# A graph layer's edge sums: two sorted lists of edges instead of one, and three rank chunks

## The chip, the cores and the metric

The kernel runs on one core of a Trainium2 chip. The metric is device time of one execution in microseconds (us). Durations in the rows are us in timelines and stretches; "mean ns" in groups is nanoseconds. The engines are PE (TensorE, matmuls; PEld is its load of weights), DVE (VectorE), ACT (ScalarE), POOL (GpSimd) and SP (SyncE, which issues transfers). Lines such as L1100 are lines of the kernel before.

## The reference

The model has 6250 nodes of 256 values, 200,000 edges with 128 values each, and several layers. The change touches only the first graph layer:

```
xn = _layernorm(x)
in_deg  = minimum(segment_sum(1, dst), 511);  out_deg = minimum(segment_sum(1, src), 511)
sum3d   = segment_sum(edge_attr @ W_sum + b_sum, src)
cent    = sigmoid(centralities @ W_cent + b_cent);  vor = sigmoid(voronoi @ W_vor + b_vor)
gnn     = xn + z_in[in_deg] + z_out[out_deg] + cent + vor + sum3d
x       = x + gnn + mix(xn)          # mix: linear attention over all nodes, W_qkv, W_out, gamma
```

Behind it follow a feed-forward layer on the upper half of the nodes, a second graph layer over dst, a second attention and a mixture of experts. None of these is touched.

## The kernel before

The nodes lie in 50 tiles of 125 nodes; R holds x and becomes the sum, 50 tiles of 125x256 in on-chip memory. The 200,000 edges lie as 128 rows of 1568 columns (the last ones padding). Sum3d is made by sorting: each edge gets a place in a list ordered by src's tile (a "block" of 125 nodes), its 128 values and its src number are written there, and then the list is read in windows of consecutive rows. For each window, VectorE makes a one-hot of node against row, TensorE multiplies rows by one-hot and so sums the rows by node, and VectorE adds the 128x125 result to the sums of the window's block. The program is a row of sections (`nc.Block()`), in each of which every engine has its own fixed list of instructions, kept in step by semaphores; no scheduler decides anything, and a section begins when all engines have ended the one before.

Section 1 loads the ids and counts the edges of each src block: VectorE takes 20 of the 50 blocks (`count_block`, L206), ScalarE's sign passes (L425) the rest. `sort_dve` and `sort_pe` turn the counts into the start of each block in the list and into tables for the windows: `win1_s` (first row), `win1_b` (block), `win1_base` (first node).

Section 2 I call the scatter's section. VectorE's `rank_chunk` gives the places of the edges of three chunks of columns, 192, 1024 and 352 (L677, L681, L686, L706). GpSimd scatters column by column, 1563 indirect transfers of 128 rows (L623), from a ring of three buffers that SyncE fills. VectorE meanwhile sorts the dst counts, splits the ids into two digits and makes one-hots of the digits (L649, L652), 131 groups for src and as many for dst; TensorE multiplies them (L918), which counts the degrees. The norm stage follows: per tile VectorE normalises x (L744), adds it to R (L746), makes the two arguments of the sigmoids (L748, two instructions) and adds the two sigmoids of the tile two back (L737, two instructions); ScalarE makes the sigmoids (L873) and copies TensorE's transposes of the normalised tile (L875) to XT. Then the attention, whose result VectorE adds to R in five-tile steps (L822 to L831, "the mix add").

Section 3 (the window section) does 248 windows of 1024 rows. SyncE loads them (L1046, 516 KB each, eight buffers), VectorE makes one-hots of 128x1000 (L1100) and adds (L1092), TensorE does eight matmuls a window (L1156; each is two records in the trace). GpSimd clears the sums (L1055) and, tile by tile, gathers the rows z_in[in_deg] and z_out[out_deg] (L1062) and adds both to R (L1069, L1071), over four slots of buffers. When the windows are done, ScalarE copies the sums tile by tile (L1142), TensorE multiplies by W_sum (L1169), and VectorE adds to R (L1126) and takes statistics (L1122).

What sets the order around the change is thus the text of each engine's part. VectorE makes the one-hot of window g ahead of the sum of window g-2:

```
windows(0)
with dve.Fori(1, NW1 // U) as i:
    windows(i)
```

Of the kernel before, what the change touches and what calls it, by code (L numbers as in the profile page):

```python
# [12 lines left out]
F32 = mybir.dt.float32  # L13
# [20 lines left out]
W1 = 1024  # L34
R1 = W1 // 128
W2 = 256
NW1 = -(-((E + NT * (W1 - 1)) // W1) // 8) * 8
# [54 lines left out]
def program(nc, a, out):  # L92
# [39 lines left out]
    rows_d = nc.dram_tensor("rows_by_src", (E + W1 + Q * EPAD, ED + 1), F32, kind="Internal").ap()  # L132
# [63 lines left out]
    def sort_dve(dve, ch, tools, hi, width, tab_b, tab_s, first2, signs, base=None):  # L196

        mask, cnt, tot, first, col, col_i, cum, row, win_f, ps, counted, summed = tools
        shift = width.bit_length() - 1
# [3 lines left out]
        def count_block(b, u):  # L203
            if not isinstance(b, int) or b >= 2:
                at(dve, block_counted, b - 1, passed["dve"])
            dve.tensor_scalar(mask[:, u * EC:(u + 1) * EC], hi[:], iota_f[:, bass.ds(b, 1)], 0.0,  # L206
                              ALU.is_equal, ALU.add, accum_out=cnt[:, bass.ds(b, 1)]).then_inc(block_counted, 1)
# [40 lines left out]
        ch.step(dve.tensor_scalar(tab_s[:], row[:, 0:nw], float(E), None, ALU.min))  # L248
# [48 lines left out]
    first_src = sbuf(s01, "first_src", [Q, NT])  # L297
    first_dst = sbuf(s01, "first_dst", [Q, NT])
# [5 lines left out]
    with ExitStack() as ctx:  # L304
# [36 lines left out]
        def _(sp):  # L341
# [40 lines left out]
        def _(dve):  # L382
# [14 lines left out]
            ch.step(dve.tensor_copy(pos_f[:, EF:EC], pad_pos[:]))  # L397
# [18 lines left out]
            sort_dve(dve, ch, src_tools, hi_src, W1, win1_b, win1_s, first_src, (sign_sums, signs_summed, SIGN_FROM), win1_base)  # L416

        @block.scalar
        def _(act):
            act.wait_ge(hi_ready, 1)  # L420

            for b in range(SIGN_FROM, NT + 1):
                if b >= SIGN_FROM + 2:
                    act.wait_ge(signs_summed, b - SIGN_FROM - 1)
                act.activation(signs[:, b % 2 * EC:(b % 2 + 1) * EC], hi_src[:], ACT.Sign, bias=above[:, b:b + 1],  # L425
# [3 lines left out]
        def _(pe):  # L429
            pe.wait_ge(falls_ready, 1)  # L430
            pe.matmul(ps[0:1, 3, 0:1], falls[:, 3:4], ones[:, 0:1], start=True, stop=True).then_inc(falls_summed, 1)
            sort_pe(pe, src_tools, NW1)
# [4 lines left out]

    def tiles(eng, body, ch=None, per=0, n=NT):

        body(0, 0, 0)  # L440
        body(1, 1, 0)
        with eng.Fori(1, n // 2) as i:
            if ch:
                ch.base -= per
                ch.enter(i, per)
            body(2 * i, 0, i)
            body(2 * i + 1, 1, i)
        if ch:
            ch.base += per
            ch.leave(n // 2 - 1)  # L450
# [13 lines left out]

    with s01, ExitStack() as ctx:
# [3 lines left out]
        w_qkv = sbuf(ctx, "w_qkv", [128, 2 * 768])  # L469
# [16 lines left out]
        kmax_t = sbuf(ctx, "kmax_t", [128, NT * 2])  # L486
# [17 lines left out]
                     XT[:, 0:NW2], XT[0:1, NW2:2 * NW2], win_f, pqkv, sem("d_counted"), sem("d_summed"))  # L504
        split = XT[:, 3 * EC:4 * EC]
        dst_signs = XT[:, 7 * EC:8 * EC].bitcast(BF16)
        dst_sums, dst_summed = sbuf(ctx, "dst_sums", [Q, 64]), sem("dst_summed")
# [4 lines left out]
        CHUNKS = ((0, 192), (192, 1216), (1216, EC))  # L512
        masks = XT[:, 6 * EC:6 * EC + 3 * 512].bitcast(BF16).rearrange("p (m c) -> p m c", m=3)
        chunk_sums, chunk_summed = sbuf(ctx, "chunk_sums", [Q, 2 * 64]), sem("chunk_summed")
# [5 lines left out]
        pos_dst, dst_mask = XT[:, 2 * EC:3 * EC].bitcast(I32), XT[:, 3 * EC:4 * EC].bitcast(BF16)  # L520
# [15 lines left out]
        o_ready, o_read, o_normed, r_raised = (sem(s) for s in ("o_ready", "o_read", "o_normed", "r_raised"))  # L536
        block = ctx.enter_context(nc.Block())
# [94 lines left out]
        def _(dve):  # L632
# [77 lines left out]
            for k in range(len(CHUNKS)):  # L710
                rank_chunk(k)
# [1782 lines left out]
```

## Time and profile before

| | us |
|---|---|
| median of three timed runs (lowest, highest) | 7172.75 (7168.64, 7175.04) |
| the profiled execution | 7176.11 |
| its span | 7174.3 |
| busy in the span: PE / PEld / DVE / ACT / POOL | 3621.6 / 2671.9 / 3357.0 / 780.5 / 3695.4 |
| TensorE's mean granted clock | 0.887 |

The page divides the span in 40 equal slices of 179 us; each digit is the busy share in tenths:

```profile
PE   0002111111111639699899666565655555554896
DVE  8942222222222994688843455455533333338423
ACT  8300000000000022200132200000000000003231
POOL 2767777777776000086011466666666666640353
```

The scatter is the stretch of sevens on POOL, slices 2 to 13. The nines on DVE behind it are the one-hots that are left over, then come the norms and the attention, and the 8 and 6 on POOL with the 9 9 on PE in slices 18 to 20 are the window section. What follows, from slice 20 on, is untouched. An engine with a low share over the whole span can still be the limit of a stretch, so the rows below go stretch by stretch.

### The profile page before, as it was taken

To read this page: it belongs to the slowest core of one execution; us is meant where nothing else is said; L and a number is where in the kernel's file an instruction comes from. 1 tells how busy PE (TensorE), PEld (TensorE's weight loads), DVE (VectorE), ACT (ScalarE), POOL (GpSimd) and SP (SyncE) were. 2 spreads that over 40 slices of the span, in tenths; PEclk is the share of its full clock that TensorE was granted. 3 is DMA by queue.
4 is the path that set the end of the run, shared out by engine and by line. 5 is a ranking of instruction groups with operands and counts; after the bars stand their busy time and mean duration, and the time that the engine had idled before them with its cause. 6 is when DMAs were issued, how large, how long until landed. Compare 5 with 4: busy or idle time off the path is not lost. (4 is left out here: it accounts for less than half of the span.)

```text
span 7174.3 us, 56574 instructions
## 1 busy us (share of the span) xinstructions
PE 3621.6 (50%) x15558; PEld 2671.9 (37%) x15558; DVE 3357.0 (47%) x6257; ACT 780.5 (11%) x1759; POOL 3695.4 (52%) x3884
## 2 busy tenths in 40 slices
PE   0002111111111639699899666565655555554896
PEld 0000000000000215499788443333444333434785
DVE  8942222222222994688843455455533333338423
ACT  8300000000000022200132200000000000003231
POOL 2767777777776000086011466666666666640353
PEclk9999999999999999899999877877777777765998
DMA  4323333333332000099500333333333333352124
GB/s 105 97 89 96 91 95 95 92 95 93 94 95 75 0 2 1 1 321 321 177 1 2 106 91 92 92 91 92 92 93 93 93 93 93 93 69 91 50 72 151
DMA packets 577688, 661.27 MB, mean 92 GB/s; under 512 B 214095, under 2 KB 447625, under 8 KB 577187
## 3 DMA queue, kind: packets, MB, share of 16 engines
q0 software_dynamic: 145440, 364.03, 17.6%
q1 hardware_dynamic: 366046, 286.87, 13.7%
q10 hardware_dynamic: 65956, 7.55, 0.7%
q8 instruction: 98, 1.61, 0.1%
q14 instruction: 148, 1.20, 0.1%
HBM read 518.73 MB, written 139.39 MB: 92 GB/s over the span
## 5 line engine op out<-in xcount | busy, mean ns | idle before, releaser
L1651 POOL DMA_INDIRECT rows<-projected_rows,pw_in x1664 | 1594.1, 958 | 862.0 <-issue 460.5
L623 POOL DMA_INDIRECT rows_by_src<-ring,pos_src x1563 | 1522.5, 974 | 618.4 <-issue 608.0
L1900 PE MATMUL pg<-rows,hot 128*125 128x256 f32 x3328 | 1114.7, 487 | 984.1 <-DVE hot L1740 760.6
L1900 PEld LDWEIGHTS pg<-rows,hot 128*125 128x125 f32 x3328 | 759.1, 240 | 1327.9 <-DVE hot L1740 890.1
L918 PE MATMUL pqkv<-hots 128*126 128x450 bf16 x1042 | 458.5, 595 | 1534.3 <-issue 1352.1
L1666 DVE TENSOR_TENSOR agg<-agg,pg 125x256 f32 x832 | 347.5, 418 | 1373.1 <-remote 981.3
L918 PEld LDWEIGHTS pqkv<-hots 128*126 128x126 bf16 x1042 | 193.4, 216 | 1800.2 <-issue 1466.5
L649 DVE TENSOR_TENSOR hots<-pctx,src_low 128x1800 bf16<-128x1800 f32 x131 | 264.8, 2022 | 978.8 <-remote 752.6
L1156 PE MATMUL pw<-hot,win 128*128 128x125 f32 x3968 | 454.8, 277 | 79.7 <-DVE hot L1100 78.6
L1156 PEld LDWEIGHTS pw<-hot,win 128*128 128x128 f32 x3968 | 449.1, 193 | 85.7 <-DVE hot L1100 79.0
L649 DVE TENSOR_TENSOR hots<-pctx,XT 128x1800 bf16<-128x1800 f32 x131 | 264.0, 2015 | 333.1 <-remote 278.5
L1740 DVE SCALAR_TENSOR_TENSOR hot<-pw_in,m_block_first,g_numbers 128x250 f32<-128x250 int32 x832 | 391.5, 471 | 34.3 <-issue 16.1
L1055 POOL MEMSET acc<- 128x6375 f32 x1 | 5.4, 5411 | 742.9 <-POOLq L104 742.9
L1100 DVE SCALAR_TENSOR_TENSOR hot<-win,win_base,iota_f 128x1000 f32<-128x1000 f32 x248 | 334.7, 1350 | 17.6 <-issue 9.4
L189 ACT ACT_TABLE_LOAD x3 | 3.8, 1283 | 2277.6 <-DMA degree_counts<-hots 2277.6
L255 PE MATMUL pqkv<-d_cnt,lower 128*128 128x50 f32 x2 | 0.7, 434 | 463.7 <-DVEq L219 463.7
L1299 POOL TENSOR_SCALAR agg<-agg,deg 125x256 f32<-125x256 f32 x50 | 46.7, 935 | 338.3 <-PE f_py L1507 338.3
L2407 PE MATMUL e_ph<-XT 128*128 128x256 f32 x896 | 204.6, 382 | 1.5 <-ACT XT L2369 0.8
L2315 POOL DMA_INDIRECT XT<-moe_rows,e_row_from x112 | 108.4, 968 | 185.5 <-SPq L2287 151.7
L2418 PE MATMUL e_py<-e_w,XT 128*128 x896 | 202.5, 379 | 0.0
L2323 POOL DMA_INDIRECT moe_results<-XT,e_row_to x112 | 120.4, 1075 | 159.1 <-DVE XT L2354 155.2
L2354 DVE TENSOR_TENSOR XT<-e_py,e_b 128x256 f32<-128x256 f32 x112 | 47.5, 425 | 325.9 <-PE e_py L2418 324.4
(431 smaller groups left out, 5762.8 us busy)
## 6 DMA issues: line engine op xcount, KB each, us to landing
win<-rows_by_src SPq DMA_DIRECT2D x248, 516.0 KB
ring<-in_edge_attr SPq DMA_DIRECT2D x142, 704.0 KB
rows<-projected_rows,pw_in POOLq DMA_INDIRECT x1664
rows_by_src<-ring,pos_src POOLq DMA_INDIRECT x1563
XT<-moe_results SPq DMA_DIRECT2D x25, 448.0 KB
e_w<-in_L_ffn_W SPq DMA_DIRECT2D x16, 512.0 KB
pw_in<-pairs_by_dst SPq DMA_DIRECT2D x432, 2.0 KB
pw_in<-pairs_by_dst ACTq DMA_DIRECT2D x400, 2.0 KB
```

What stands on the lines that cost most here:

```text
L623: pool.indirect_dma_start(rows_d, bass.IndirectOffsetOnAxis(ap=pos_src[:, c:c + 1].bitcast(U32), axis=0), ring4[:, n % RINGS, c - n * HC, ...
L649: dve.tensor_tensor(hots[:, o:o + width * LOW].rearrange("p (c n) -> p c n", c=width), numbers[:, 0:LOW].unsqueeze(1).to_broadcast([Q, wid ...
L918: mm = pe.matmul(pqkv[0:ABREAST * HI, which, 0:ABREAST * LOW], hots[:, o + LO + j * HI:o + LO + (j + ABREAST) * HI], hots[:, o + j * LOW:o ...
L1100: dve.scalar_tensor_tensor(out=hot[:, (s % 4) * R1 * P:(s % 4 + 1) * R1 * P].rearrange("p (r n) -> p r n", r=R1), in0=keys.unsqueeze(2).to ...
L1156: mm = pe.matmul(pw[:, s % 4, 0:P], win[:, s * RC + r * (ED + 1):s * RC + r * (ED + 1) + ED], hot[:, ((s % 4) * R1 + r) * P:((s % 4) * R1 ...
L1651: pool.indirect_dma_start(rows[:, (2 * (s % RU) + r) * D:(2 * (s % RU) + r + 1) * D], None, proj_d, bass.IndirectOffsetOnAxis(ap=pairs_of( ...
L1666: dve.tensor_tensor(tile, tile, pg[0:P, bank, 0:D], ALU.add).then_inc(acc_done, 1)
L1740: dve.scalar_tensor_tensor(out=hot[:, (s % 4) * 2 * P:(s % 4 + 1) * 2 * P].rearrange("p (r n) -> p r n", r=2), in0=keys.unsqueeze(2).to_br ...
L1900: mm = pe.matmul(pg[0:P, s % 4, 0:D], hot[:, ((s % 4) * 2 + r) * P:((s % 4) * 2 + r + 1) * P], rows[:, (2 * (s % RU) + r) * D:(2 * (s % RU ...
L2323: pool.indirect_dma_start(moe_y_d, bass.IndirectOffsetOnAxis(ap=row_to[:, V * t + v:V * t + v + 1].bitcast(U32), axis=0), yw[:, (V * u + v ...
L2407: mm = pe.matmul(ph[:, m, 0:MW], w1s[:, (2 * (t % 2) + k) * EXP_H + m * 128:(2 * (t % 2) + k) * EXP_H + (m + 1) * 128], xT[:, (2 * (t % 2) ...
L2418: mm = pe.matmul(py[:, v, 0:D], hT[:, (t % 2 * NH + m) * MW + v * 128:(t % 2 * NH + m) * MW + (v + 1) * 128], w2[:, bass.ds((e * NH + m) * ...
```

## The change

The list becomes two. The first 1216 columns (the first two rank chunks) go into list A, 155,648 edges; the remaining columns, 44,352 edges, into list B, each sorted by itself, each in its own tensor. A window is 768 rows instead of 1024, so six matmuls instead of eight; A has 254 windows, B 112. Section 1 sorts A only; VectorE sorts B in section 2 between the second and the third rank chunk. The windows of A are summed at the end of section 2, with buffers in XT and in the one-hots' tile, loaded over ScalarE's queue; section 3 keeps B's windows. There VectorE takes over the second z add, one turn after every second window from the tenth, and GpSimd has six slots. The sums lie in XT and go to TensorE without ScalarE's copy. In the norm stage ScalarE makes the normalised tile (scale and shift), and VectorE's six instructions a tile become four.

```diff
-W1 = 1024
+W1 = 768
+CA = 1216
+EA = Q * CA
+EB = E - EA
...
-        CHUNKS = ((0, 192), (192, 1216), (1216, EC))
+        CHUNKS = ((0, 192), (192, CA), (CA, EC))
...
-                    pool.indirect_dma_start(rows_d, bass.IndirectOffsetOnAxis(ap=pos_src[:, c:c + 1].bitcast(U32), axis=0),
+                    pool.indirect_dma_start(rows_a_d if c < CA else rows_b_d, bass.IndirectOffsetOnAxis(ap=pos_src[:, c:c + 1].bitcast(U32), axis=0),
...
-            for k in range(len(CHUNKS)):
-                rank_chunk(k)
+            for k in range(len(CHUNKS) - 1):
+                rank_chunk(k, first_src)
+            dve.wait_ge(ranked, len(CHUNKS) - 1)
+            split_digits()
+            sort_dve(dve, ch, src_b_tools, hi_src[:, CA:EC], W1, EB, win1_b[:, NWA:NW1], win1_s[:, NWA:NW1], first_src_b,
+                     (src_b_sums, src_b_summed, 0), win1_base[:, NWA:NW1])
+            rank_chunk(len(CHUNKS) - 1, first_src_b)
...
+                ch.step(dve.scalar_tensor_tensor(out=Rt(t), in0=Rt(t), scalar=grown[:, t:t + 1], in1=c[:, 0:D], op0=ALU.mult, op1=ALU.add))
+                ch.step(dve.scalar_tensor_tensor(out=Rt(t), in0=c[:, D:2 * D], scalar=shift[:, t:t + 1], in1=Rt(t), op0=ALU.add, op1=ALU.add))
...
+            dve.memset(acc[:], 0.0).then_inc(xt_free, 1)
...
+            for g in range(NWA + 2):
+                if g < NWA:
+                    dve.wait_ge(a_win_in[g % A_WINS], g // A_WINS * 16 + 16)
+                    keys = a_win(g).rearrange("p (r c) -> p r c", r=R1)[:, :, ED]
+                    dve.scalar_tensor_tensor(out=a_hot(g).rearrange("p (r n) -> p r n", r=R1),
...
+                    add_window(g - 2, blocks[(g - 2) % 8])
...
+                act.activation(xn[:, u * D:(u + 1) * D], Rt(t), ACT.Identity, bias=shift[:, t:t + 1], scale=rstd[:, t:t + 1]).then_inc(xn_ready, 1)
...
+            act.wait_ge(xt_free, 1)
+            for h in range(RINGS):
+                act.wait_ge(ring_out[h], 16 * HC * len(range(h, -(-CA // HC), RINGS)))
+            for g in range(NWA):
+                if g % 8 == 0:
+                    starts = load_values(act, win1_s, g, min(8, NWA - g), EA)
+                if g >= A_WINS:
+                    act.wait_ge(a_summed, g - A_WINS + 1)
+                act.dma_start(a_win(g), rows_a_d[bass.ds(starts[g % 8], W1), :].rearrange("(p r) c -> p (r c)", p=128)).then_inc(a_win_in[g % A_WINS], 16)
...
-        ZU = 4
+        ZU, Z_FROM = 6, 10
...
-                pool.wait_ge(z_in_added, t + 1)
-                pool.tensor_tensor(Rt(t), Rt(t), z_rows[0:P, (2 * u + 1) * D:(2 * u + 2) * D], ALU.add).then_inc(z_added, 1)
...
+            def add_z_out(t):
+
+                u = t % ZU
+                dve.wait_ge(z_in_added, t + 1)
+                dve.tensor_tensor(Rt(t), Rt(t), z_rows[0:P, (2 * u + 1) * D:(2 * u + 2) * D], ALU.add).then_inc(z_added, 1)
...
+                if g >= Z_FROM and (g - Z_FROM) % 2 == 0 and turns < NT:
+                    add_z_out(turns)
+                    turns += 1
```

Unchanged is the line in GpSimd's `gather_z(t)`, `pool.wait_ge(z_added, t - ZU + 1)`, and the loop that calls `gather_z(t + ZU - 1)` ahead of the add of tile t.

The order on VectorE in the norm stage, one tile before (R is the sum, `hots` here holds the normalised tile and the sigmoids):

```order
L744 TENSOR_SCALAR hots<-R,mean,rstd 125x256
L746 TENSOR_TENSOR R<-R,hots 125x256
L748 SCALAR_TENSOR_TENSOR hots<-wcv,nvec 125x256 x2
L737 TENSOR_TENSOR R<-R,hots 125x256 x2
L744 TENSOR_SCALAR hots<-R,mean,rstd 125x256
```

and after (`a_grown` is 1 + rstd, `a_shift` is -mean times rstd):

```order
L766 SCALAR_TENSOR_TENSOR hots<-wcv,nvec 125x256 x2
L759 SCALAR_TENSOR_TENSOR R<-R,a_grown,hots 125x256
L760 SCALAR_TENSOR_TENSOR R<-hots,a_shift,R 125x256
L766 SCALAR_TENSOR_TENSOR hots<-wcv,nvec 125x256 x2
L759 SCALAR_TENSOR_TENSOR R<-R,a_grown,hots 125x256
```

The normalisation and its add have left VectorE, and each of the two adds has become an instruction with a scalar.

The order on VectorE from the last step of the mix add into the window section, before (L837 reads whether dst is unsorted, a branch that this input does not take):

```order
L829 TENSOR_TENSOR XT<-XT,gamma 125x1280
L831 TENSOR_TENSOR R<-R,XT 125x1280
L837 TENSOR_LOAD unsorted
...
L838 UNCONDITIONAL_BRANCH
L1080 UNCONDITIONAL_BRANCH
L1100 SCALAR_TENSOR_TENSOR hot<-win,win_base,iota_f 128x1000
```

and after, still in the scatter's section:

```order
L847 TENSOR_TENSOR XT<-XT,gamma 125x1280
L849 TENSOR_TENSOR R<-R,XT 125x1280
L855 TENSOR_LOAD unsorted
...
L856 UNCONDITIONAL_BRANCH
L863 MEMSET XT 128x6375
L880 SCALAR_TENSOR_TENSOR hots<-XT,win_base,iota_f 128x750 x3
L131 TENSOR_LOAD win_b
L873 ISA
L873 TENSOR_TENSOR XT<-XT,pqkv 128x125
```

The clearing of the sums and 254 windows (L880, L873) now stand between the mix add and the end of the section.

The order on VectorE within the window section after (`pw` is a window's result; L1167 adds z_out's rows to R):

```order
L1175 SCALAR_TENSOR_TENSOR hot<-win,win_base,iota_f 128x750
L1161 ISA
L1161 TENSOR_TENSOR XT<-XT,pw 128x125
L1167 TENSOR_TENSOR R<-R,z_rows 125x256
L1175 SCALAR_TENSOR_TENSOR hot<-win,win_base,iota_f 128x750
```

and on GpSimd in the same section, where two gathers and VectorE's L1167 now alternate with one add:

```order
L1135 DMA z_rows<-in_L_gnn_z_in,z_idx 128x256
L1135 DMA z_rows<-in_L_gnn_z_out,z_idx 128x256
L1142 TENSOR_TENSOR R<-R,z_rows 125x256
L1135 DMA z_rows<-in_L_gnn_z_in,z_idx 128x256
```

The z_out add has moved from GpSimd, behind L1069, to VectorE, between a window's sum and the next one-hot.

## Rows read from the trace of the kernel before

**Rows 1.** Stretches: length, busy PE, PEld, DVE, ACT, POOL (count), PE clock, DMA share, GB/s
```profile
562.00:2319.00 1757.00, 299.76 (x681) 126.44 (x681) 445.12 (x343) 0.00 (x0) 1235.23 (x1365) 1.00 0.32 93
...
2572.00:2703.00 131.00, 34.96 (x102) 15.02 (x103) 123.61 (x300) 44.63 (x101) 0.00 (x0) 1.00 0.00 0
2985.00:3057.00 72.00, 0.00 (x0) 0.00 (x0) 68.39 (x130) 1.45 (x2) 0.00 (x0) 0.52 0.00 0
3057.00:3080.00 23.00, 16.92 (x125) 16.92 (x126) 12.91 (x15) 0.00 (x0) 20.32 (x12) 0.73 0.92 357
3080.00:3350.00 270.00, 269.25 (x2361) 265.45 (x2360) 235.78 (x296) 0.00 (x0) 239.26 (x185) 1.00 0.95 333
3350.00:3520.00 170.00, 168.68 (x1489) 166.77 (x1487) 135.54 (x186) 0.48 (x2) 8.02 (x6) 1.00 0.81 272
3520.00:3562.00 42.00, 31.72 (x100) 14.66 (x100) 37.42 (x105) 14.28 (x49) 0.72 (x17) 0.99 0.00 1
```

**Rows 2.** The scatter on GpSimd: ns min/median/max, first and last start
```profile
L623 POOL DMA_INDIRECT rows_by_src<-ring,pos_src x1563: 962/967/2017, 130.0 to 2313.2; - x196
```

**Rows 3.** Timeline of VectorE: start, duration, line, tiles, idle before and releaser
```profile
532.44 0.21 DVE L216 TENSOR_TENSOR d_cnt<-dst_sums 128x50 f32<-128x50 f32 x1
...
551.92 0.29 DVE L715 COPY pctx<-iota_f 128x128 f32<-128x128 f32 x1
...
571.25 2.03 DVE L649 TENSOR_TENSOR hots<-pctx,src_low 128x1800 bf16<-128x1800 f32 x1 [8.58 <-remote]
...
582.44 2.03 DVE L649 TENSOR_TENSOR hots<-pctx,src_low 128x1800 bf16<-128x1800 f32 x1 [8.57 <-remote]
...
2321.09 2.02 DVE L649 TENSOR_TENSOR hots<-pctx,XT 128x1800 bf16<-128x1800 f32 x1
...
2323.62 2.02 DVE L649 TENSOR_TENSOR hots<-pctx,XT 128x1800 bf16<-128x1800 f32 x1
```

**Rows 4.** Timeline of all engines at the window block's start and end
```profile
3053.18 1.49 DVE L831 TENSOR_TENSOR R<-R,XT 125x1280 f32<-125x1280 f32 x1
...
3057.03 5.41 POOL L1055 MEMSET acc<- 128x6375 f32 x1 [742.90 <-POOLq L104]
...
3061.76 2.56 DVE L1100 SCALAR_TENSOR_TENSOR hot<-win,win_base,iota_f 128x1000 f32<-128x1000 f32 x2 [7.09 <-DMA win<-rows_by_src]
...
3519.20 0.28 DVE L1092 TENSOR_TENSOR acc<-acc,pw 128x125 f32 x1 [1.50 <-PE pw L1156]
```

**Rows 5.** ScalarE's sign passes, 10 to 140 us, as groups
```profile
L425 ACT ACTIVATE signs<-hi_src,above 128x1568 bf16<-128x1568 bf16 x31 | 49.1, 1586 | 10.8 <-DVEq L406 10.8
```

**Rows 6.** Timeline of VectorE over one tile of the norms
```profile
2575.91 0.41 DVE L744 TENSOR_SCALAR hots<-R,mean,rstd 125x256 f32<-125x256 f32 x1
...
2576.82 0.88 DVE L748 SCALAR_TENSOR_TENSOR hots<-wcv,nvec 125x256 f32<-125x256 f32 x2
2577.61 0.88 DVE L737 TENSOR_TENSOR R<-R,hots 125x256 f32<-125x256 f32 x2
2578.53 0.41 DVE L744 TENSOR_SCALAR hots<-R,mean,rstd 125x256 f32<-125x256 f32 x1
```

**Rows 7.** VectorE's one-hots, 3375 to 3500 us: busy, mean ns, idle before
```profile
L1100 DVE SCALAR_TENSOR_TENSOR hot<-win,win_base,iota_f 128x1000 f32<-128x1000 f32 x70 | 88.1, 1258 | 2.5 <-issue 2.5
```

**Rows 8.** One-hots and z rows, 3075 to 3350 us, as groups
```profile
L1100 DVE SCALAR_TENSOR_TENSOR hot<-win,win_base,iota_f 128x1000 f32<-128x1000 f32 x151 | 212.4, 1407 | 5.9 <-issue 5.9
L1062 POOL DMA_INDIRECT z_rows<-in_L_gnn_z_in,z_idx x46 | 68.3, 1484 | 12.5 <-POOL R L1071 12.5
L1071 POOL TENSOR_TENSOR R<-R,z_rows 125x256 f32<-125x256 f32 x47 | 67.2, 1430 | 3.7
L1062 POOL DMA_INDIRECT z_rows<-in_L_gnn_z_out,z_idx x47 | 56.7, 1205 | 14.3 <-issue 14.3
L1069 POOL TENSOR_TENSOR R<-R,z_rows 125x256 f32<-125x256 f32 x48 | 53.0, 1104 | 0.9
```

**Rows 9.** Timeline of GpSimd, one z add
```profile
3201.00 0.72 POOL L1071 TENSOR_TENSOR R<-R,z_rows 125x256 f32<-125x256 f32 x1
```

More of the change, by code:

```diff
@@ L431, in _ @@
             pe.matmul(ps[0:1, 3, 0:1], falls[:, 3:4], ones[:, 0:1], start=True, stop=True).then_inc(falls_summed, 1)
[L432 to L450, printed above, removed]
+            sort_pe(pe, src_tools, NWA)
     def each_tile(body, n=NT):
@@ L536, in program, with a_win, a_hot @@
         o_ready, o_read, o_normed, r_raised = (sem(s) for s in ("o_ready", "o_read", "o_normed", "r_raised"))
+        RC, A_WINS, A_HOTS = R1 * (ED + 1), 8, 4
+        a_win_in = [sem(f"a_win_in{s}") for s in range(A_WINS)]
+        xt_free, a_hot_ready, a_summed, a_added = (sem(s) for s in ("xt_free", "a_hot_ready", "a_summed", "a_added"))
+        def a_win(g):
+            o = ACC + g % A_WINS * RC
+            return XT[:, o:o + RC]
+        def a_hot(g):
+            return hots[:].bitcast(F32)[:, g % A_HOTS * R1 * P:(g % A_HOTS + 1) * R1 * P]
         block = ctx.enter_context(nc.Block())
@@ L854, in _ @@
-            act.wait_ge(chunk_summed, len(CHUNKS[:-1]) * (NT + 1))
+            end = CHUNKS[0][1]
+            for b in range(NT + 1):
+                if b >= 2:
+                    act.wait_ge(chunk_summed, b - 1)
+                act.activation(dst_signs[:, b % 2 * EC:b % 2 * EC + end], hi_src[:, 0:end], ACT.Sign, bias=above[:, b:b + 1],
+                               accum_out=chunk_sums[:, b:b + 1]).then_inc(chunk_summed, 1)
+            act.wait_ge(chunk_summed, NT + 1)
+            for b in range(NT + 1):
+                if b >= 2:
+                    act.wait_ge(src_b_summed, b - 1)
+                act.activation(dst_signs[:, b % 2 * EC:b % 2 * EC + EC - CA], hi_src[:, CA:EC], ACT.Sign, bias=above[:, b:b + 1],
+                               accum_out=src_b_sums[:, b:b + 1]).then_inc(src_b_summed, 1)
@@ L855, in _ @@
+            act.wait_ge(src_b_summed, NT + 1)
             for b in range(NT + 1):
@@ L1005, in _ @@
             each_tile(attend)
+            for g in range(NWA):
+                pe.wait_ge(a_hot_ready, g + 1)
+                if g >= 4:
+                    pe.wait_ge(a_added, g - 3)
+                for r in range(R1):
+                    mm = pe.matmul(pqkv[:, g % 4, 0:P], a_win(g)[:, r * (ED + 1):r * (ED + 1) + ED], a_hot(g)[:, r * P:(r + 1) * P],
+                                   start=(r == 0), stop=(r == R1 - 1))
+                mm.then_inc(a_summed, 1)
     end_section()
@@ L1086, in add @@
                 at(dve, win_summed, g + 1, passed["dve"])
-                if isinstance(g, int) and g == 0:
-                    dve.wait_ge(init2, 1)
-                else:
+                if not isinstance(g, int) or g:
                     at(dve, acc_done, g, passed["dve"])
@@ L1111, in _ @@
-            windows(0)
-            with dve.Fori(1, NW1 // U) as i:
-                windows(i)
-            b = load_values(dve, win1_b, NW1 - 2, 2, NT)
-            for k in range(2):
-                add(NW1 - 2 + k, (U - 2 + k) % 4, b[k])
+                if g >= 2:
+                    if (g - 2) % 8 == 0:
+                        blocks = load_values(dve, win1_b, NWA + g - 2, min(8, NWB - g + 2), NT)
+                    add(g - 2, (g - 2) % 4, blocks[(g - 2) % 8])
+                if g >= Z_FROM and (g - Z_FROM) % 2 == 0 and turns < NT:
+                    add_z_out(turns)
+                    turns += 1
@@ L1118, in _ @@
+            for t in range(turns, NT):
+                add_z_out(t)
             dve.wait_ge(z_added, NT)
```

175 lines of the change are left out of this document (90 added, 85 removed).

## The prediction

> **What bounds the kernel now.** I read the table of busy time per engine in stretches first, since no engine bounds the whole span: the stretches have different limits [rows 1]. From 562 to 2319 us GpSimd scatters rows to DRAM and nobody else is busy: VectorE works 445 of 1757 us, ScalarE not at all. The scatter instructions take 967 ns each, one every 1.397 us (1563 from 130.0 to 2313.2) [rows 2]. Next I read VectorE's timeline there [rows 3]. The one-hots that count degrees come some 11 us apart while the scatter runs, each after a wait of 8.6 us for something finished elsewhere, and 2.53 us apart once the scatter is over. A group is 2.70 us of work, so 445.12/2.70 = 165 groups were made in those 1757 us, 10.6 us each; with the few before 562, about 170 of the 262 groups stand beside the scatter and the rest behind it, and the path is: scatter, remaining one-hots, norms, attention, mix add, windows. The last VectorE instruction of the mix ends at 3054.67, the window block starts at 3057.03, its first one-hot at 3061.76, its last sum at 3519.48 [rows 4]. In that block TensorE is busy 269.25 of 270 and 168.68 of 170 us: it is the limit, at 113.7 ns a matmul record (437.93 us over 3850 records), 16 records a window of 1024 rows, 1.82 us [rows 1]. VectorE works 1.46 us a window (135.54 over 1489/16 = 93 windows), the DMA engines 1.48 us (0.81 of 170 over 93), so both are near but under it. GpSimd is meanwhile busy 239 of 270 us with the z rows.
>
> The sums below stand against the profiled execution, 7176.11 us; the median of the three timed runs is 7172.75, 3.4 less, which I take off at the end.
>
> **Fronts and scatter.** ScalarE's 31 sign passes shrink from 1568 to 1216 columns: in proportion 31 x 1.586 x 352/1568 = 11.0 us at most, 0 at least; part of an instruction does not shrink, so I take 9 [rows 5]. GpSimd starts that much earlier and so ends that much earlier. VectorE now sorts the second list between rank chunks two and three. The sort of the other key, the same steps, took from 532.44 to 551.92, 19.5 us [rows 3]. I take 20; that GpSimd's third-chunk columns wait for it is excluded, since they come after 1216 x 1.397 us. A delay of 20 us leaves 20/10.6 = 1.9 fewer groups made beside the scatter, and each costs 2.53 us later: +4.8. The two together: -4 (from -9 to +5).
>
> **Norms.** A tile takes 2578.53 - 2575.91 = 2.62 us on VectorE, six operations [rows 6]. After: the pair that stays, 0.79 to the next start, and two chained operations of two inputs, 0.48 each with 0.04 between as the two chained ones now have, 1.04. So 1.83, times 50: -39.5, and three small steps ahead add 1: -38.5. ScalarE takes the normalisation; it now works 44.63/50 = 0.89 us a tile on 762 columns [rows 1], so 256 columns more leave it under 1.78 and VectorE ahead. If it does not, nothing of the gain beyond 2.62 - 1.78 is lost. Bounds: -30 to -45.
>
> **List A, 254 windows of 768 rows, put behind the mix add.** The program's order of VectorE has the cleared sums and the first list-A one-hot after the last mix add, so this whole stretch lies on the path. Clear of 6375 columns: 5.41 us as GpSimd's clear took [rows 4]; no row has VectorE clearing, and from 0 it could reach the 7.4 us that 1280 columns in 1.49 us give; I take 5.4. First load and start values: 4.7, as from 3057.03 to 3061.76. One-hot of 750: 0.75 x 1.258 = 0.95, say 1.0 [rows 7]. Then TensorE: 254 x 12 records x 113.75 ns = 346.7. TensorE stood still before (clock 0.52 from 2985 to 3057) and started slow: 125 records in 16.92 busy us where 149 fit, 2.7 us lost [rows 1]; the same here. Tail 0.5. Together 361.0. The 2.4 us between mix and window block stay, only split in two. VectorE needs 0.75 x 1.258 + 0.2 and a register load, some 1.25 a window, under 1.365. The loads are 0.75 of the bytes, 1.11 us a window by bytes; if each costs as much as before, 1.48, they hold the stretch: +29. Bounds: -5 to +29.
>
> **List B and the z rows.** TensorE would need 112 x 1.365 = 153 us. But VectorE adds a z_out row tile after every second window from the tenth, in its own order between one-hots, and GpSimd's next gather waits for that add: with six slots, gather t+5 waits for z_out add t-1, whose z_in add GpSimd made just before. Nothing runs ahead there. One turn is: VectorE's add 0.42 [half of the 0.88 pair, rows 6], its pick-up about 0.1 (an estimate, below the 0.27), GpSimd's pick-up 0.27 (12.5/46), gather 1.48, gap 0.30 (14.3/47), gather 1.21, GpSimd's own add [rows 8]. While GpSimd gathers, VectorE makes its two windows, about 2.5 us, and then waits; the add finds VectorE waiting, so I take its undisturbed 0.72 [rows 9] and not the 1.10 or 1.43 of the groups. 4.50 us. What is queued behind the waiting VectorE add are the next two one-hots, and TensorE waits for those. Bounds: gathers at the 0.97 of the scatter, 3.75; the add at 1.43, 5.2. Block: 4.7 + 1.0 + 9 x 1.365 + 1 = 19 to the first turn, 0.4, 49 x 4.5 = 220.5, and 5 for the last windows: 245. Before: 3519.48 - 3057.03 = 462.45. So -217.5 (from -254 to -183).
>
> **Projection.** Without ScalarE's staging: VectorE was busy 37.42 of 42 us there [rows 1], so at most -4.6; I take -3. The extra pad write, the earlier digit split and the other tables cost nothing that I can see: they lie beside the scatter, which lasts 2183 us; without that cover a few us.
>
> **Sum.** -4 - 38.5 + 361 - 217.5 - 3 = +98; 7274.1 for a profiled execution, 7271 as a median. In short: 366 windows of 768 rows are 281,088 rows where 253,952 were, the second list's windows are paced by the z turns, and the idle time beside the scatter stays idle.
>
> **A rule against the row.** In the traces GpSimd's gathers take 1484 and 1205 ns beside VectorE's one-hots, where a scatter takes 967, and VectorE's one-hot 1407 instead of 1258 ns [rows 2, 7, 8]. The Trainium skill, SBUF — State Buffer, section "Who interferes with whom", says that a VectorE instruction with two SBUF inputs contends with a GpSimd instruction that reads SBUF, and not with one that only writes it. By that the adds would be held and the gathers, if they mainly write descriptors, would not; the turn would then be 3.75 and the time 7234. The rows hold gathers up too, so I go by them.
>
> **Rivals.**
> 1. Gathers run at the 0.97 us of the scatter, because VectorE now waits for nearly half of each turn. For it: VectorE was busy 236 of 270 us before and will be busy some 2.9 of 4.5 us. Against: the gather starts just as VectorE resumes its one-hots. 49 x 0.75 = 37 less: 7234. Chance 0.13.
> 2. The turns do not hold VectorE and the second block runs at TensorE's pace, 153 + 12 = 165 us: +98 - 80 = +18, 7191. For it: z rows took 5.8 us a tile before (the four groups of rows 8 and the two gaps) and held nobody in the block. Against: the order of waits just told, and a turn's lower bound of 3.75 over the 2.73 us of two windows. Chance 0.04.
> 3. The loads of list A do not shrink with the window, 1.48 us each: +29, 7300. For it: as many descriptors a load as before (one a partition). Against: the rate of 272 to 333 GB/s looks like bytes [rows 1]. Chance 0.07.
> 4. The other side, faster: the late completions beside the scatter get shorter, as it writes two tensors and VectorE has other steps. The place is the one-hots' wait of 8.58 us. To pay for 98 us, 98/2.53 = 39 more groups must be made beside the scatter, 209 instead of 170, which is from 8.6 us a group instead of 10.6; at 8 us a group it would be some 55 groups, 139 us, and 7130. Against: the pace is the same near 580 and near 2310 us, whatever list is written. Chance 0.06.
> 5. The change does not do what it says: the sum of the first list stands in the scatter's block but not beside the scatter. That is part of my forecast, and its reverse (the scheduler lets it run beside) is excluded by the engines' fixed orders.
>
> **How the numbers follow.** The forecast has 0.70. Its own bounds reach from about 7225 (short turns) to 7335 (long turns and slow loads together). Rivals 1 and 3 lie inside; rivals 2 and 4 lie below. I let the range begin at 7212, between rivals 1 and 2, and end at 7332. A difference of 0.2%, 14 us, is about what a measurement of this kernel tells from none. Faster by more needs rival 4: 0.07 with mishaps of my reading; within 0.2% takes rival 2 nearly in full plus some: 0.04; slower 0.89.
>
> **What would show it.** Right: list A's stretch lasts about 350 us at TensorE busy throughout; the second block lasts about 245 us with VectorE's longest waits on GpSimd's z_in add, every other window, and TensorE waiting for the one-hots; norm tiles at 1.83 us; one-hots beside the scatter still 10.6 us apart. Wrong: a second block near 165 us (no coupling), a TensorE that waits for loads in list A, norm tiles held by ScalarE, or more one-hot groups finished when the scatter ends.

## The result, and the profile of the changed kernel

The changed kernel takes 7246.03 us in the median of six runs (7244.29 to 7253.82); the kernel before, with further runs beside it, 7169.45 (7164.08 to 7175.04, six runs). The ratio is 1.0108 with a 95% interval of 1.0095 to 1.0121: slower by 77 us, some 68 to 87. A rise of 98 was forecast. The profiled execution of the changed kernel took 7242.07 us, 66 more than that of before; the sums below are made between these two, since the rows come from them (that of before lay 7 us over its median, that of after 4 under).

The stretches of the changed kernel that answer to [rows 1], in the same columns (the limits are moved to where the work now lies):

```profile
553.00:2307.00 1754.00, 308.78 (x701) 129.44 (x700) 454.85 (x362) 0.00 (x0) 1240.07 (x1366) 1.00 0.32 93
...
3013.00:3026.00 13.00, 0.40 (x2) 0.40 (x3) 6.83 (x3) 0.00 (x0) 0.00 (x0) 0.50 0.28 79
3026.00:3200.00 174.00, 174.00 (x1541) 174.00 (x1541) 153.56 (x258) 0.00 (x0) 0.00 (x0) 0.99 0.89 301
3200.00:3364.00 164.00, 164.00 (x1471) 164.00 (x1470) 145.97 (x245) 0.00 (x0) 0.00 (x0) 1.00 0.85 287
3390.00:3592.00 202.00, 143.17 (x1190) 136.02 (x1190) 132.41 (x248) 0.00 (x0) 144.42 (x137) 1.00 0.80 248
3592.00:3634.00 42.00, 37.09 (x142) 19.21 (x140) 37.87 (x115) 0.00 (x0) 0.72 (x17) 1.00 0.03 4
```

The first line is the scatter: VectorE and TensorE are each only some 10 us busier in it than before (454.85 against 445.12, 308.78 against 299.76), so hardly anything has moved there. The second is the start of list A, TensorE's granted clock at 0.50, the lower of its two levels; the next two are list A, with TensorE busy in every microsecond; the fifth is the window section. There TensorE is busy 143 of 202 us, VectorE 132, GpSimd 144: no engine is the limit, which is what a ring of engines that wait for one another looks like. The timeline at the sections' ends, which answers to [rows 4]:

```profile
3011.02 1.49 DVE L849 TENSOR_TENSOR R<-R,XT 125x1280 f32<-125x1280 f32 x1
3015.06 5.37 DVE L863 MEMSET XT<- 128x6375 f32 x1 [2.55 <-issue]
...
3024.54 1.97 DVE L880 SCALAR_TENSOR_TENSOR hots<-XT,win_base,iota_f 128x750 f32<-128x750 f32 x2 [4.11 <-DMA XT<-rows_by_src_a]
3025.60 0.79 PE L1081 MATMUL pqkv<-hots,XT 128*128 128x125 f32 x2 [83.27 <-DVE hots L880]
...
3365.93 0.28 DVE L873 TENSOR_TENSOR XT<-XT,pqkv 128x125 f32 x1 [1.05 <-PE pqkv L1081]
...
3371.86 1.00 DVE L1175 SCALAR_TENSOR_TENSOR hot<-win,win_base,iota_f 128x750 f32<-128x750 f32 x1 [5.64 <-DMA win<-rows_by_src_b]
...
3596.74 0.28 DVE L1161 TENSOR_TENSOR XT<-XT,pw 128x125 f32 x1 [1.05 <-PE pw L1216]
```

The mix ends at 3012.51, list A at 3366.21, the window section (from 3367.5) at 3597.02. So the ledger in us, before against after:

| step | before | after | change | forecast |
|---|---|---|---|---|
| to the end of the mix | 3054.67 | 3012.51 | -42.2 | -42.5 |
| list A, with the step into the window section | 2.4 | 355.0 | +352.6 | +361 |
| window section | 462.5 | 229.5 | -233.0 | -217.5 |
| from there to the end of the span | 3654.8 | 3643.0 | -11.8 | -3 |
| sum | | | +65.6 | +98 |

One and a half turns of the window section, VectorE (DVE) and GpSimd (POOL) apart, are the heart of it:

```profile
3448.62 0.43 DVE L1167 TENSOR_TENSOR R<-R,z_rows 125x256 f32<-125x256 f32 x1 [1.58 <-POOL R L1142]
3448.96 0.99 DVE L1175 SCALAR_TENSOR_TENSOR hot<-win,win_base,iota_f 128x750 f32<-128x750 f32 x1
3449.87 0.28 DVE L1161 TENSOR_TENSOR XT<-XT,pw 128x125 f32 x1
3450.07 0.99 DVE L1175 SCALAR_TENSOR_TENSOR hot<-win,win_base,iota_f 128x750 f32<-128x750 f32 x1
3450.98 0.28 DVE L1161 TENSOR_TENSOR XT<-XT,pw 128x125 f32 x1
3452.84 0.43 DVE L1167 TENSOR_TENSOR R<-R,z_rows 125x256 f32<-125x256 f32 x1 [1.58 <-POOL R L1142]
```

```profile
3449.32 1.47 POOL L1135 DMA_INDIRECT z_rows<-in_L_gnn_z_in,z_idx  x1 [0.73 <-DVE R L1167]
3451.09 0.96 POOL L1135 DMA_INDIRECT z_rows<-in_L_gnn_z_out,z_idx  x1 [0.30 <-issue]
3452.07 0.73 POOL L1142 TENSOR_TENSOR R<-R,z_rows 125x256 f32<-125x256 f32 x1
```

VectorE's add (3448.62) ends at 3449.05; GpSimd's first gather starts 0.27 later and takes 1.47; the second 0.96; GpSimd's add 0.73; VectorE's next add follows 0.03 behind it. One turn is 4.22 us. VectorE stands 1.58 us of it waiting for GpSimd, GpSimd 0.73 for VectorE's add. All turns, waiting or not, average (3590.2 - 3389.5)/49 = 4.10 us. Here is also why only one gather is long: the first starts in the middle of a one-hot (3448.96 to 3449.95) and ends 0.84 behind that one-hot's end, the second starts just after the next one-hot has ended. It is so throughout the section: of its 100 gathers 49 start during a one-hot, and each of these ends 0.82 to 0.84 behind that one-hot's end; the other 51 take 0.95 to 0.99.

### The profile page after: what moved, and what is told of

It reads as the page before. It is cut to its first block and busy times, and to the rows that moved or that the text cites. A ratio compares the mean times of both kernels' runs of the same rounds, so it can differ in the third digit from the quotient of the medians.

```text
span 7240.0 us, 55903 instructions
## 1 busy us (share of the span) xinstructions
PE 3673.0 (51%) x15976; PEld 2718.8 (38%) x15976; DVE 3384.4 (47%) x6459; ACT 750.6 (10%) x1759; POOL 3598.2 (50%) x3833
## 3 DMA queue, kind: packets, MB, share of 16 engines
q14 instruction: 165, 1.34, 0.1%
## 5 line engine op out<-in xcount | busy, mean ns | idle before, releaser
L635 POOL DMA_INDIRECT rows_by_src_a<-ring,pos_src x1216 | 1190.2, 979 | 478.5 <-issue 470.2
L1135 POOL DMA_INDIRECT z_rows<-in_L_gnn_z_in,z_idx x50 | 71.5, 1429 | 1102.8 <-ACTq L1095 1065.6
L635 POOL DMA_INDIRECT rows_by_src_b<-ring,pos_src x347 | 337.0, 971 | 132.6 <-issue 130.4
L1081 PE MATMUL pqkv<-hots,XT 128*128 128x125 f32 x3024 | 340.2, 276 | 83.3 <-DVE hots L880 83.3
L1081 PEld LDWEIGHTS pqkv<-hots,XT 128*128 128x128 f32 x3024 | 340.0, 193 | 83.7 <-DVE hots L880 83.7
L880 DVE SCALAR_TENSOR_TENSOR hots<-XT,win_base,iota_f 128x750 f32<-128x750 f32 x252 | 250.6, 994 | 5.5 <-DMA XT<-rows_by_src_a 5.5
```

What stands on the lines that cost most here:

```text
L635: pool.indirect_dma_start(rows_a_d if c < CA else rows_b_d, bass.IndirectOffsetOnAxis(ap=pos_src[:, c:c + 1].bitcast(U32), axis=0), ring4[ ...
L880: dve.scalar_tensor_tensor(out=a_hot(g).rearrange("p (r n) -> p r n", r=R1), in0=keys.unsqueeze(2).to_broadcast([128, R1, P]), scalar=win1 ...
L1081: mm = pe.matmul(pqkv[:, g % 4, 0:P], a_win(g)[:, r * (ED + 1):r * (ED + 1) + ED], a_hot(g)[:, r * P:(r + 1) * P], start=(r == 0), stop=(r ...
```

## The experiments

They ran on four chips (0, 5, 12 and 13 in the record), on which the kernel before takes 7193 to 7206 us in the median, not the 7169 of the first measurement. So each is read by its distance from the kernel before on the same chip, and the absolute times in the expectations by theirs from 7169 and 7246. The changed kernel itself was run again on one of the four only, so that a difference of two such distances from different chips is a comparison across chips; where it matters, the stretches of the traces are set beside it.

**The changed kernel itself on one of these chips (after_again).** No edit. 

> The changed kernel as it is, beside before on the chip of the experiments, so that the others can be set against it: 68 to 87 us above before, as on the first chip.

 Measured: ratio 1.0112 (1.0095 to 1.0129), +81 us. This is the mark for the four kernels that follow (d1 and d2 ran on chip 12, p1 on 13, p2 on 0 like this one).

**The z rows beside list A (d1_z_beside_a).** In the scatter's section, behind the mix add, GpSimd gathers and adds both; VectorE has no turns.

```diff
+            pool.wait_ge(xt_free, 1)
...
+            for t in range(ZU - 1):
+                gather_z(t)
+            for t in range(NT):
+                if t + ZU - 1 < NT:
+                    gather_z(t + ZU - 1)
+                add_z(t)
...
-                if g >= Z_FROM and (g - Z_FROM) % 2 == 0 and turns < NT:
-                    add_z_out(turns)
-                    turns += 1
```

> The changed kernel with the whole z phase (gathers and both adds) on GpSimd in the scatter's section behind the mix add, beside list A, and no VectorE turns in the window section. Theory (the turns hold VectorE and through it TensorE): the window section falls from 229 to about 112 x 1.33 + 13 = 162 us; list A's 340 us rise by 0 to 20 as VectorE's one-hots lengthen to 1.1 us beside GpSimd; so 47 to 67 less than the changed kernel, 7179 to 7199. Rival (the section is long because of its own start and GpSimd's gathers in it matter little): less than 20 us, 7226 or more.

 Measured: ratio 1.0004 (0.9994 to 1.0013), +2 us, so 79 us less than the changed kernel, more than expected. The traces show 68 of it: the window section lasts 157.5 us (3374.98 to 3532.46) instead of 229.5, and list A, from the end of the mix to its last sum, 357.5 instead of 353.7. The other 11 lie outside these two stretches and are not explained; the two kernels ran on different chips. The groups of GpSimd and of list A's and B's matmuls in it:

```profile
L1109 PE MATMUL pqkv<-hots,XT 128*128 128x125 f32 x3024 | 341.0, 276 | 86.2 <-DVE hots L908 86.2
...
L908 DVE SCALAR_TENSOR_TENSOR hots<-XT,win_base,iota_f 128x750 f32<-128x750 f32 x252 | 281.3, 1116 | 6.1 <-DMA XT<-rows_by_src_a 6.1
L1204 PE MATMUL pw<-hot,win 128*128 128x125 f32 x1344 | 151.9, 277 | 6.9 <-DVE hot L1170 6.9
...
L653 POOL DMA_INDIRECT ring<-in_L_gnn_z_in,z_idx x50 | 66.7, 1333 | 730.6 <-DVE XT L891 717.2 <-POOL R L662 11.9 <-issue 1.5
```

List B's 1344 records now take 151.9 us with 6.9 of idle ahead of the first: the section runs at TensorE's pace. List A is hardly slower for GpSimd beside it: its one-hots rise from 994 to 1116 ns, nearly all under cover of TensorE. The section's own start was not the cost, so the rival is out. This run takes away both VectorE's turns and GpSimd's work in the section. What GpSimd's work costs there without turns is read from g0 below: its windows take 1.36 us while the z rows are gathered and added (2162 records, 12 a window, from 3080 to 3325 us) and 1.34 afterwards. So it is the turns that cost.

**A later gather, and the numbers in PSUM (d2_gather_later, p1_psum_numbers, p2_psum_later).** Two single edits and both together (the kernel keeps the windows' results in PSUM and its other tiles in SBUF; the second edit copies the node numbers, which the one-hots compare with, from SBUF to PSUM):

```diff
-            for t in range(ZU - 1):
+            for t in range(ZU - 2):
                 gather_z(t)
             for t in range(NT):
-                if t + ZU - 1 < NT:
-                    gather_z(t + ZU - 1)
+                if t + ZU - 2 < NT:
+                    gather_z(t + ZU - 2)
```

```diff
+            ch.step(dve.tensor_copy(numbers_p[:, 0, 0:P], iota_f[:, 0:P]))
...
-                                             in1=iota_f[:, 0:P].unsqueeze(1).to_broadcast([128, R1, P]),
+                                             in1=numbers_p[:, 0, 0:P].unsqueeze(1).to_broadcast([128, R1, P]),
```

> The changed kernel with GpSimd's gather put one tile later in its loop (gather t+4 ahead of the z_in add of tile t, same six slots), so that a gather needs the z_out add of the tile before last and not of the last. Theory (the turn of 4.1 us is one closed ring of VectorE's add, GpSimd's two gathers and its add, with a pick-up at each hand-over): GpSimd alone then sets the pace, 1.47 + 0.30 + 0.96 + 0.30 + 0.77 = 3.8 at most and 3.3 if the first gather falls to 0.97, so 15 to 40 us less, 7206 to 7231. Rival (the turn is the sum of GpSimd's work and no ring): no change, 7246.

> The changed kernel, but the node numbers that VectorE's list-B one-hots compare with lie in PSUM, so that these one-hots have one input from SBUF and not two. Theory (a gather that starts while such a one-hot runs is held until it ends; the Trainium skill, SBUF, State Buffer, section Who interferes with whom, says that a VectorE instruction with two SBUF inputs locks out a GpSimd instruction that reads SBUF): the z_in gather falls from 1.47 to about 0.97 us, the turn from 4.22 to 3.7, and the kernel is 20 to 25 us shorter than the changed kernel, so 52 to 57 us above before. Rival (the gather is long because it follows a semaphore or the transfers of the windows): gather and time unchanged, 76 us above before.

> p1_psum_numbers with the gather one tile later, as in d2_gather_later. With nothing held by the one-hots, this tells the ring of hand-overs from GpSimd's own work. Ring theory: p1's turn of 3.6 us is a ring (VectorE's add 0.43, pick-up 0.26, two gathers and a gap 2.2, add 0.73); with the gather later GpSimd alone sets the pace, 0.96 + 0.30 + 0.95 + 0.73 + 0.3 = 3.2, or VectorE's two windows and its add, about 3.0, so the turn is 3.0 to 3.3 and the time 15 to 30 us under p1, 25 to 40 above before. Rival (d2 gained 0.2 us a turn because GpSimd's work is the turn): 3.6 us stays, 53 above before.

Measured against before: d2 1.0093 (1.0077 to 1.0110), +67; p1 1.0073 (1.0056 to 1.0089), +54; p2 1.0040 (1.0026 to 1.0054), +30. VectorE's z_out adds in d2, p1 and p2 (line, durations, first and last start, one line from each kernel):

```profile
L1167 DVE TENSOR_TENSOR R<-R,z_rows x50: 409/426/978, 3394.0 to 3584.8; 125x256 f32<-125x256 f32 x50
```

```profile
L1168 DVE TENSOR_TENSOR R<-R,z_rows x50: 411/426/980, 3397.0 to 3573.7; 125x256 f32<-125x256 f32 x50
```

```profile
L1168 DVE TENSOR_TENSOR R<-R,z_rows x50: 411/420/932, 3394.9 to 3546.2; 125x256 f32<-125x256 f32 x50
```

The distance from first to last over 49 is 3.89, 3.61 and 3.09 us a turn, where the changed kernel has 4.10. Over the 49 turns that is 10, 24 and 50 us less, and the times fell by 14, 27 and 51. The gathers in p1, as groups from 3390 to 3572 us, show what PSUM did:

```profile
L1177 DVE SCALAR_TENSOR_TENSOR hot<-win,win_base,numbers_p 128x750 f32<-128x750 f32 x102 | 100.9, 989 | 0.0
L1136 POOL DMA_INDIRECT z_rows<-in_L_gnn_z_in,z_idx x44 | 42.1, 957 | 43.2 <-DVE R L1168 43.2
L1136 POOL DMA_INDIRECT z_rows<-in_L_gnn_z_out,z_idx x44 | 41.9, 952 | 13.5 <-issue 13.5
```

Both gathers now take 0.95 us although one-hots run beside them: 92 of the 100 start during a one-hot, and all take 0.95 to 0.98. That the second input comes from PSUM is the only difference. This agrees with the Trainium skill, SBUF — State Buffer, section "Who interferes with whom": a VectorE instruction with two SBUF inputs contends with a GpSimd instruction that reads SBUF, and one with a single SBUF input (outside its two-port modes) does not. A gather reads its column of indices there; that this is the read which is held is likely, but no run moves the indices. d2 met less than expected, because without the ring both gathers came to start under an instruction of VectorE with two SBUF inputs, the first under its z add and the second under a one-hot (VectorE, then GpSimd):

```profile
3451.15 0.43 DVE L1167 TENSOR_TENSOR R<-R,z_rows 125x256 f32<-125x256 f32 x1 [1.42 <-POOL R L1142]
...
3452.60 0.99 DVE L1175 SCALAR_TENSOR_TENSOR hot<-win,win_base,iota_f 128x750 f32<-128x750 f32 x1
```

```profile
3451.28 1.13 POOL L1135 DMA_INDIRECT z_rows<-in_L_gnn_z_in,z_idx  x1 [0.16 <-issue]
3452.71 1.71 POOL L1135 DMA_INDIRECT z_rows<-in_L_gnn_z_out,z_idx  x1 [0.30 <-issue]
3454.44 0.73 POOL L1142 TENSOR_TENSOR R<-R,z_rows 125x256 f32<-125x256 f32 x1
```

The first gather ends 0.83 behind the add, the second 0.83 behind the one-hot, and GpSimd nearly fills the turn. With the hold gone too (p2) VectorE no longer waits for GpSimd at all. Its z_out adds as groups, in the changed kernel from 3390 to 3592 us and in p2 from 3390 to 3550:

```profile
L1167 DVE TENSOR_TENSOR R<-R,z_rows 125x256 f32<-125x256 f32 x49 | 21.7, 443 | 69.5 <-POOL R L1142 69.5
```

```profile
L1168 DVE TENSOR_TENSOR R<-R,z_rows 125x256 f32<-125x256 f32 x50 | 22.2, 443 | 0.0
```

So the ring is shown: p1 to p2 is the later gather alone, 0.52 us a turn and 24 us of time. Two causes thus make up the turn, the ring and the hold, and taking away one uncovers part of the other.

**ScalarE's norms alone, on the kernel before (e1_norms).** The edit is the norm part of the change, with its ScalarE side; its core:

```diff
-                ch.step(dve.tensor_tensor(Rt(t), Rt(t), x_u, ALU.add))
...
+                act.activation(xn[:, u * D:(u + 1) * D], Rt(t), ACT.Identity, bias=shift[:, t:t + 1], scale=rstd[:, t:t + 1]).then_inc(xn_ready, 1)
```

> The kernel before with the norm stage of the changed kernel alone (ScalarE scales and shifts, VectorE has four operations a tile). My theory: the stage is bound by VectorE alone, so 50 x 0.77 = 38 us less than before, about 7131. Rival: what VectorE saves is lost again to ScalarE or to TensorE's transposes behind it, so that under 15 us are left, 7155 or more.

 Measured: ratio 0.9953 (0.9937 to 0.9970), -35 us. VectorE's stage, with the three small steps ahead of it, runs from 2573.4 to 2666.7, 93.3 us, where before it took 131.0 (2571.6 to 2702.6). The rival is out.

**Windows of 768 rows, one list (e2_w768_one_list, g0_one_list_straight).** In e2 only the width changes (and the division by it in `sort_dve`); g0 also writes VectorE's windows out one by one.

```diff
-W1 = 1024
+W1 = 768
...
+            for g in range(NW1 + 2):
...
-            windows(0)
-            with dve.Fori(1, NW1 // U) as i:
-                windows(i)
```

> The kernel before with windows of 768 rows and still one list: 312 windows instead of 248, 3744 matmul records instead of 3968; z adds both on GpSimd as before. Theory (it is the second list and its place that cost, not the window size): 312 windows at 1.33 to 1.37 us, 415 to 427 instead of 456 us, so 29 to 41 us less than before, about 7133. Rival A (a smaller window costs VectorE a fixed part and VectorE becomes the limit, near 1.46 us a window with GpSimd beside it): 455 us, no change. Rival B (loads do not shrink, 1.48 us): 462, 6 us more.

> One list in windows of 768 rows as in e2_w768_one_list, with VectorE's part of the window section written out window by window (as in the changed kernel) instead of a loop of eight. Theory (e2's 1.53 us a window came from VectorE's loop, its register work and the stall at each round, since list A of the changed kernel ran 1.334 us a window written out): 312 x 1.34 + up to 20 for GpSimd beside it = 418 to 438 us instead of before's 456, so 20 to 40 us less than before. Rival (the stall is TensorE's own loop, which stays): as e2, 20 to 30 us more than before.

Measured: e2 1.0039 (1.0025 to 1.0054), +28 us; g0 0.9964 (0.9950 to 0.9978), -25. My first theory fell with e2. As groups, e2 from 3380 to 3500 us, then g0 from 3370 to 3470, both with GpSimd already done:

```profile
L1154 PE MATMUL pw<-hot,win 128*128 128x125 f32 x957 | 110.9, 276 | 9.6 <-DVE acc L1090 9.6
...
L1098 DVE SCALAR_TENSOR_TENSOR hot<-win,win_base,iota_f 128x750 f32<-128x750 f32 x80 | 79.9, 999 | 3.2 <-issue 3.2
L1090 DVE TENSOR_TENSOR acc<-acc,pw 128x125 f32 x80 | 22.7, 284 | 20.5 <-PE pw L1154 14.5 <-issue 2.1
```

```profile
L1145 PE MATMUL pw<-hot,win 128*128 128x125 f32 x898 | 100.4, 275 | 0.0
...
L1098 DVE SCALAR_TENSOR_TENSOR hot<-win,win_base,iota_f 128x750 f32<-128x750 f32 x75 | 74.6, 994 | 0.3
```

80 windows in 120 us, 1.50 apiece, against 75 in 100, 1.34. The one-hot is the same; the loop is the difference. In e2 TensorE waits 9.6 us for VectorE's sums and each stops the other in turn; in g0 TensorE never waits, although its own part is still a loop. So a smaller window leaves VectorE too little slack for its loop, and it gains only when that is written out.

**One list, straight, with the norms (g1_best_guess).** g0 with e1's edit and the numbers in PSUM. 

> g0_one_list_straight with ScalarE's norms (e1_norms) and with the node numbers of the one-hots in PSUM. Theory: the gains add, 35 for the norms, 20 to 40 for the windows, and with the numbers in PSUM one-hots and z rows no longer hold each other, so that the windows run at 1.34 throughout: 70 to 78 us less than before. Rival as for g0: the windows give nothing, about 10 us less than before.

 Measured: ratio 0.9910 (0.9893 to 0.9926), -63 us, faster than both kernels, but less than the 70 to 78 expected: e1's -35 and g0's -25 make up nearly all of it. With the numbers in PSUM the windows beside the z rows did come down to 1.34 us (1566 records from 3050 to 3225), but in g0 they already took no more than 1.36, so there was little left to gain. Against d1 (two lists, no turns, norms too) one list has 312 windows instead of 364, 52 x 1.34 = 70 us, and only one start: from the end of the mix to the last sum d1 takes 516.3 us and g1 435.3, 81 less (65 by the distances from before, across two chips).

**What keeps the time beside the scatter idle (f1_counting_loop, f2_wider_groups, g2_best_wider).** The degree one-hots and counting as loops; in groups of 18 columns and two slots; and the latter on g1.

```diff
+                with dve.Fori(1, rounds) as i:
+                    for k in range(SLOTS):
+                        group(i * SLOTS + k, i * (SLOTS * GROUP) + k * GROUP, GROUP, k)
```

```diff
-        SLOTS, GROUP = 3, 4 * ABREAST
+        SLOTS, GROUP = 2, 6 * ABREAST
```

> The kernel before with the one-hots of the degrees and TensorE's counting written as loops of three groups instead of 262 groups written out. Question: what makes a group take 10.6 us beside the scatter. Theory (the engines wait there for their next instructions, since VectorE starts 8 us late although its buffers have long been free): with a loop whose instructions stay where they are, a group takes 2.6 to 4 us, all 262 end beside the scatter, and what stood behind the scatter, some 230 us, moves beside it: 150 to 230 us less than before if nothing else waits for the scatter's end. Rival (semaphores or the on-chip memory are slow while GpSimd scatters, whatever the code's form): 10.6 us a group as before, no change.

> The kernel before with the degree one-hots in groups of 18 columns and two slots instead of 12 columns and three (same memory). Question: is the wait beside the scatter one per group or one per unit of work. Theory (one late event per group, about 8 us whatever the group's size): a group takes 4 + 8 = 12 us for 18 columns instead of 10.6 for 12, so about 2600 of the 3126 columns are done when the scatter ends instead of 2040, and some 560/12 x 2.53 = 118 us less than before. Rival (the rate goes by work, as if VectorE or TensorE were slowed in proportion): 15.9 us a group, no change.

> g1_best_guess with the wider groups of f2_wider_groups. Theory: both gains add, 63 + 118 = 181 us less than before. Rival (the rate goes by work): as g1_best_guess, 63 less.

Measured: f1 1.0005 (0.9995 to 1.0014), f2 0.9994 (0.9984 to 1.0003): nothing. g2 0.9902 (0.9886 to 0.9919), -72 us, which the intervals do not part from g1. The groups' first one-hots from 1000 to 2200 us, beside the scatter, before and in f2 (count, durations, first and last start):

```profile
L649 DVE TENSOR_TENSOR hots<-pctx,src_low x86: 628/2033/2033, 1001.7 to 1871.8; 128x1800 bf16<-128x1800 f32 x85, 128x450 bf16<-128x450 f32 x1
L649 DVE TENSOR_TENSOR hots<-pctx,XT x32: 2032/2033/2033, 1883.7 to 2193.9; 128x1800 bf16<-128x1800 f32 x32
```

```profile
L649 DVE TENSOR_TENSOR hots<-pctx,src_low x57: 2502/2970/2971, 1008.5 to 1872.0; 128x2700 bf16<-128x2700 f32 x56, 128x2250 bf16<-128x2250 f32 x1
L649 DVE TENSOR_TENSOR hots<-pctx,XT x21: 2969/2971/2971, 1886.1 to 2191.7; 128x2700 bf16<-128x2700 f32 x21
```

That is (2193.9 - 1001.7)/117 = 10.2 us a group of 12 columns and (2191.7 - 1008.5)/77 = 15.4 a group of 18. The rate goes by columns, not by groups, and the loop's form does not matter. Both of my theories here fell. TensorE does a matmul for every three columns in either kernel, so an event of 2.55 us for each matmul would fit as well; no run tells this from VectorE's share of the work. What holds VectorE in that stretch stays open.

## Why the prediction was right, and where it was not

The direction, the place of the loss and the order of the terms were as forecast; the time lies inside the range, 25 us under the forecast. The difference comes from sizes: list A and the window section were taken too long, the projection's gain too small.

- **Fronts and scatter: -4 forecast, -4.1 measured, by two errors that cancel.** GpSimd started 9.0 us earlier, as said, but the first degree one-hot came at 580.99 instead of 552.46, 28.5 later where I had 11: the sort of list B cost some 25, not 20, and the dst sort behind it took 31.8 (548.65 to 580.45) instead of the 19.5 of [rows 3]. Behind the scatter's end 7.5 us more of one-hots were left, not 4.8. Against that the last scatter instruction started 11.5 us earlier, not 9.
- **Norms: -38.5 forecast, -38.1 measured.** The working by start distances held, and ScalarE did not become the limit; e1 shows the same alone.
- **List A: +361 forecast, +352.6 measured.** The start was longer than its terms: 13.1 us from the end of the mix to the first matmul, of which 2.55 is an issue gap. The steps that missed are the number of windows and TensorE's pace. List A has 252 windows and not 254: its matmuls are 3024 records, 12 a window (so 364 windows of 768 rows in all, not 366). Two windows less are 2.7 us. And I took 113.75 ns a record from [rows 1], where VectorE's windows were a loop; written out, list A ran at 164.00 us over 1471 records, 111.5 ns, so 1.34 us a window (the sums' distance) instead of 1.365, 6 us over 252. That the loop is the reason is carried over from e2 and g0; no run writes windows of 1024 rows out. Rival 3 (loads that do not shrink) is out, 0.85 to 0.89 DMA share with TensorE never waiting.
- **Window section: 245 forecast, 229.5 measured.** The mechanism, a closed turn between VectorE and GpSimd with TensorE waiting behind, is what d1, p1 and p2 show. Its size was too large: 4.10 us on average instead of 4.50, 20 us over 49 turns, against which the first turn came at 22 instead of 19 us. The term that was mis-sized is the second gather, 0.96 and not the 1.21 of [rows 8], since that mean came from a VectorE that was busy nearly all the time; the first gather (1.48 forecast, 1.47) and GpSimd's own add (0.72 and 0.73) were right. So rival 1 was half true: one of the two gathers ran free.
- **Projection: -3 forecast, with -4.6 as the most.** From the last sum to the last statistics 40.7 us became 34.1: -6.6, beyond my bound. The traces bear it out: with ScalarE's copy (before, e1, e2, g0, g1, g2) this step takes 40.6 to 45.5 us, without it (the changed kernel and d1, d2, p1, p2) 34.0 to 34.1. I had bounded the gain by VectorE's idle time in a stretch of 42 us; the edit also wrote the tiles out where a loop of two stood, and which of the two gave more than the bound was not tried. Another 5 us less stand in later stretches that the change does not touch; no experiment aims at them, and they are of the size by which two executions of one kernel differ.
- **The rule on ports.** I weighed it with the reading that a gather mainly writes. p1 shows the rule at work and that reading wrong: the gather is held as an instruction that reads SBUF is by the rule (its column of indices is the read that the kernel's text shows). The price by which I set it aside, both gathers held, was wrong for one of them.
- **Rivals 2 and 4.** The lower bound of the turn, 3.75, stayed above two windows' time; even p2's 3.09 stays above 2.68. The groups beside the scatter went on as before: 172 were made by its end instead of 174, 10.2 us apart in both kernels. The forecast's 10.6 came from taking 2.70 us of busy time for a group, where the two one-hots overlap a little.

## What to carry to other kernels

When one engine takes over a step from another to share the load, look at what the other waits for next: if its next transfer needs that step, the two form a ring that no engine's busy share shows, and one tile more of slack in the order of the hand-overs can take a good part of the cost away (14 us here alone, 24 with the gathers no longer held). Read a pace from a stretch whose form of code is the one that will run; the same one-hots and matmuls (windows of 768 rows) took 1.50 us a window in VectorE's loop and 1.34 written out. Splitting a list that is cut in windows per block costs windows for each part (364 instead of 312), and moving a part into a section with idle time gains only if it is ordered to run in that time.

## What the runs showed of the chip

- A GpSimd gather that starts during a VectorE one-hot with two inputs in SBUF ends 0.82 to 0.84 us behind that one-hot, wherever in it the gather started (all 49 in the changed kernel's window section, 1.03 to 1.67 us long); 41 that start during VectorE's z add in d2 end 0.83 to 0.84 behind that. With the one-hots' second input in PSUM a gather takes 0.95 to 0.98 us beside them, and the one-hot stays at 989 ns.
- VectorE's clear of 128x6375 took 5.37 us, GpSimd's 5.41 [rows 4].
- Beside GpSimd's scatter VectorE's and TensorE's counting goes on at a quarter of its free rate (10.2 us a group against 2.53), in proportion to the columns and not to the number of groups; why is not known.
